# Layer norms and first products of a graph-attention layer moved into the attention steps before it, a settling arm in two parts, and logits copied in another order

## What was changed

- The layer norms behind step two run pair by pair on VectorE inside the step (`norm_1`, `norm_2`, `rectify`), with the inverse root on GpSimd (`scale`) in place of ScalarE's square root over the whole array; z and x of a pair are loaded by a small DMA. The residual h is added on PE, in step one's projection.
- PE turns the new h of a pair and multiplies it with W and with W a, in new events of the slots (`flip`, `wh`, `dst`), with one more round of slots at the end of step two. The whole-array part behind step two is gone. The row of d scores is made from DRAM for the first 14 pairs, and on PE for the last ones.
- `settle` first tests each tile of a pair by itself; only an open tile goes into `search`, and equal values at the border are told apart by a replacement of up to eight values. It makes the two last passes itself, and `keep` stands in the other arm.
- Both halves of the next pair's first logits are copied at the head of a VectorE step, and PE makes the second half in slot 10 in place of 13.
- FEW is 24.0 in place of 20.0 and BUMP 1.6 in place of 2.0 (the estimate of the border for rows with few values above it).

The core of the diff:

```diff
-FEW = 20.0
-BUMP = 2.0
+FEW = 24.0
+BUMP = 1.6
...
             if g + 2 < NP and s == 3:
                 yield ("form", G + 2, 0)
-            if g >= 2 and s == 5:
+            if 2 <= g < NP + 2 and s == 5:
                 yield ("norm", G - 2, 0)
-            if g >= 2 and s == 7:
+            if 2 <= g < NP + 2 and s == 7:
                 yield ("out", G - 2, 0)
             if g >= 2 and n == 0 and s == 9:
                 yield ("q", G - 2, 0)
+            if g >= 3 and n == 1 and s == 9:
+                yield ("flip", G - 3, 0)
+            if g >= 3 and n == 1 and s == 11:
+                yield ("wh", G - 3, 0)
+            if g >= NP + 1 and n == 1 and s == 11:
+                yield ("dst", G - 3, 0)
         for n_ in range(STEPS):
             for g_ in range(2):
                 ring["form", NP * n_ + g_, 0] = len(ring)
-            for g_ in range(NP + 2):
+            for g_ in range(NP + 2 + n_):
                 for s_ in range(16):
...
+            def load_zx(f):
+                if f == 0:
+                    sp.wait_ge(lg_full, 2 * NT)
+                    sp.wait_ge(z_store, 16 * NP)
+                else:
+                    sp.wait_ge(x2_store, 16 * f)
+                    sp.wait_ge(ln_done, f)
+                sp.dma_start(zh_in, z_dram[0, f]).then_inc(zx_load, 16)
+                sp.dma_start(x_in, x_v[:, 2 * f:2 * f + 2, :]).then_inc(zx_load, 16)
+            def store_x2(f):
+                sp.wait_ge(x2_ready, f + 1)
+                sp.dma_start(x2_dram[2 * f:2 * f + 2].rearrange("t p d -> p t d"), x_in).then_inc(x2_store, 16)
+            def store_wh(f):
+                sp.wait_ge(tp_out, ring["wh", NP + f, 0] + 1)
+                sp.dma_start(z_dram[0, f], h2_new).then_inc(wh_store, 16)
+                if f < NP - 2:
+                    sp.dma_start(q_dram[0, f, 0, :].rearrange("(j p) -> p j", p=P), ends[:, 2 * f:2 * f + 2, 1],
+                                 allow_slow_non_contiguous=True).then_inc(ends_store, 16)
...
+                    if g >= 3 and n == 1:
+                        store_x2(g - 3)
+                        load_zx(g - 2)
                     if has_a:
                         load_adj(2 * G - 1, 0)
                     if g >= 2 and n == 0 and g - 2 < NP - 1:
...
+            def scale(f, ready, done):
+                pool.wait_ge(ready, f + 1)
+                pl.tensor_tensor(ln_r[:], ln_v[:], half_minus[:], ALU.pow)
+                pl.drain()
+                pl.tensor_tensor(ln_t[:], ln_r[:], ln_r[:], ALU.mult)
+                pl.drain()
+                pl.tensor_tensor(ln_t[:], ln_t[:], ln_v[:], ALU.mult)
+                pl.drain()
+                pl.tensor_scalar(ln_t[:], ln_t[:], -0.5, 1.5, ALU.mult, ALU.add)
+                pl.drain()
+                pl.tensor_tensor(ln_r[:], ln_r[:], ln_t[:], ALU.mult).then_inc(done, 1)
             for n in range(STEPS):
                 moments(NP * n)
                 moments(NP * n + 1)
-                for g in range(-1, NP - 1):
+                for g in range(-1, NP + 2 + n):
                     G = NP * n + g
+                    if n and g >= 3:
+                        scale(g - 3, spread_2, scale_2)
+                    if g + 1 >= NP:
+                        if n and g < NP + 2:
+                            scale(g - 2, spread_1, scale_1)
+                        continue
...
             def settle(G, tiles):
                 for j in range(2):
+                    v.scalar_tensor_tensor(sel[:, j, :], cum[:, j, 0:TOP], need[:, j:j + 1], srt[:, j, 1:1 + TOP],
+                                           ALU.is_lt, ALU.mult)
+                v.tensor_scalar(try_t[:], vst[:], 8.5, None, ALU.mult)
+                v.memset(each, 0.0)
+                v.drain()
+                for j in range(2):
+                    v.scalar_tensor_tensor(drop[:, j, 0:TOP], sel[:, j, :], vst[:, j:j + 1], sel[:, j, :], ALU.is_le,
+                                           ALU.mult, accum_out=below[:, j:j + 1])
+                v.tensor_tensor(try_m[:], srt[:, :, 1 + TOP], vst[:], ALU.is_ge)
+                v.drain()
+                v.tensor_tensor(open_row[:, :, 2], below[:], try_t[:], ALU.is_gt)
+                v.drain()
+                v.tensor_tensor(open_row[:, :, 2], open_row[:, :, 2], try_m[:], ALU.max)
+                for j in range(2):
+                    v.max(last_kept[:, j, :], drop[:, j, 0:TOP])
+                v.drain()
+                v.tensor_reduce(each[:, :, 0], open_row[:], AX.X, ALU.max)
+                to_search = any_row_of_each()
+                for j in range(2):
+                    with v.If(to_search[j] != 0):
+                        search(G, tiles[j], j)
+                for j in range(2):
+                    v.match_replace(w_buf[:, 0:N], last_kept[:, j, :], tiles[j], 2.0)
                     v.drain()
+                    v.scalar_tensor_tensor(tiles[j], w_buf[:, 0:N], vst[:, j:j + 1], tiles[j], ALU.is_gt, ALU.mult
+                                           ).then_inc(e_kept, 1)
                     v.drain()
+            def search(G, tile, j):
+                one, k = slice(j, j + 1), 2 * (G % 2) + j
+                border_t, inv, goal = hi[:, k:k + 1], irho[:, k:k + 1], tgt[:, k:k + 1]
...
+                v.scalar_tensor_tensor(w_buf[:, 0:N], tile, cur[:, 0, one], tile, ALU.is_gt, ALU.mult,
+                                       accum_out=cur[:, 1, one])
...
+                take_off(tile, j, goal)
+                v.memset(vst[:, one], 0.0)
+                v.drain()
...
+            def spread(src, done):
+                v.tensor_reduce(ln_m[:], src, AX.X, ALU.add)
+                v.drain()
+                v.tensor_scalar(ln_m[:], ln_m[:], 1.0 / D, None, ALU.mult)
+                v.drain()
+                v.tensor_tensor(zh_in, src, ln_m[:].unsqueeze(2).to_broadcast([P, 2, D]), ALU.subtract)
+                v.drain()
+                for j in range(2):
+                    v.scalar_tensor_tensor(w_buf[:, N - 2 * D + D * j:N - D + D * j], zh_in[:, j, :], 1.0, zh_in[:, j, :], ALU.mult, ALU.mult,
+                                           accum_out=ln_v[:, j:j + 1])
+                v.drain()
+                v.tensor_scalar(ln_v[:], ln_v[:], 1.0 / D, LN_EPS, ALU.mult, ALU.add).then_inc(done, 1)
+            def norm_1(f):
+                dve.wait_ge(tp_out, ring["out", NP + f, 0] + 1)
+                dve.wait_ge(zx_load, 32 * (f + 1))
+                if f == 0:
+                    dve.wait_ge(s_gb, 32)
+                v.tensor_tensor(zh_in, zh_in, z_out[:], ALU.add)
+                v.tensor_tensor(x_in, x_in, b_sb.unsqueeze(1).to_broadcast([P, 2, D]), ALU.add)
+                v.drain()
+                spread(zh_in, spread_1)
+            def norm_2(f):
+                dve.wait_ge(scale_1, f + 1)
+                for j in range(2):
+                    v.scalar_tensor_tensor(zh_in[:, j, :], zh_in[:, j, :], ln_r[:, j:j + 1], g_sb, ALU.mult, ALU.mult)
+                v.drain()
+                v.tensor_tensor(x_in, x_in, zh_in, ALU.add).then_inc(x2_ready, 1)
+                v.drain()
+                spread(x_in, spread_2)
+            def rectify(f):
+                dve.wait_ge(scale_2, f + 1)
+                if f:
+                    dve.wait_ge(wh_store, 16 * f)
+                v.scalar_tensor_tensor(h2_new, zh_in, 0.0, ln_r[:].unsqueeze(2).to_broadcast([P, 2, D]), ALU.max, ALU.mult
+                                       ).then_inc(ln_done, 1)
             for n in range(STEPS):
                 k_sums(n)
...
                 take_in(first[1], 0)
                 take_in(first[1], 1)
                 squares(NP * n + 1)
-                for g in range(NP + 2):
+                for g in range(NP + 2 + n):
                     G = NP * n + g
                     here, there = [tile_no(n, g, j) for j in range(2)], [tile_no(n, g + 1, j) for j in range(2)]
                     new = g + 1 < NP
-                    if g >= 2:
+                    if 2 <= g < NP + 2:
                         recips(2 * (G - 2))
                     if g < NP:
                         if new:
                             take_in(there[0], 0)
+                            take_in(there[0], 1)
                         under(here[0])
-                        if new:
-                            take_in(there[0], 1)
                         nearest(here[0])
+                        if n and g >= 3:
+                            norm_2(g - 3)
                         if new:
                             take_in(there[1], 0)
                         under(here[1])
                         if new:
                             take_in(there[1], 1)
-                    if g >= 2:
+                    if g >= NP and n:
+                        norm_2(g - 3)
+                        rectify(g - 3)
+                    if n and g == NP + 1:
+                        dve.wait_ge(d_load, 16)
+                        v.tensor_scalar(d_02[:, 0:FAR], d_1[:, 0:FAR], 0.2, None, ALU.mult)
```

(115 more changed lines are left out.)

263 lines of the change are left out of this document (122 added, 141 removed).

## The program it belongs to

```python
h = jnp.maximum(_layernorm(x), 0.0)
Z = 0; Xf = Xa = h                      # R = rows of (adj + I), normalized
for n in range(2):
    A = _top_p_attention(Xa, W1, W2, W3)   # q = Xa W1' W2', k = Xa W3', softmax(q k'), top-p 0.9
    Xf = R @ Xf
    Xa = A @ Xa
    Z = Z + Xf @ U1[n].T + Xa @ U2[n].T
x = x + _layernorm(h + Z) * ln_g + ln_b
h = jnp.maximum(_layernorm(x), 0.0)
Wh = h @ W
e = leaky_relu((Wh @ a[:128])[:, None] + (Wh @ a[128:])[None, :], 0.2)
e = where((adj > 0) | eye, e, -9e15)
x = x + softmax(e, axis=1) @ Wh
```

## The kernel as it stood

| | before |
|---|---|
| median of three runs | 2699.59 us (2698.91 to 2704.72) |
| profiled execution, time / span | 2707.6 us / 2705.8 us |
| PE busy | 2050.1 us (76%) |
| VectorE (DVE) busy | 2088.5 us (77%) |
| ScalarE (ACT) busy | 1864.6 us (69%) |
| GpSimd (POOL) busy | 718.9 us (27%) |
| chain that ended last, largest shares | PE 32%, ACT 21%, DVE 21%, issue 11%, DVE's sequencer 9% |
| granted TensorE clock, mean | 0.894 |

### Its profile

How to read it: one execution, slowest core, us unless ns; L and a number is a source line. 1 busy time by engine, 2 the same in 40 slices (tenths; PEclk the granted TensorE clock), 3 DMA queues, 4 the chain that set the end, 5 groups by cost and what they waited for, 6 DMA issues and landing times.

```text
span 2705.8 us, 43495 instructions
## 1 busy us (share of the span) xinstructions
PE 2050.1 (76%) x15432; PEld 1789.2 (66%) x15432; DVE 2088.5 (77%) x3633; ACT 1864.6 (69%) x2902; POOL 718.9 (27%) x1363
## 2 busy tenths in 40 slices
PE   3569999998769994487864884885888905699988
PEld 1258877887658882276743774774777903689888
DVE  3598888888898812987798878878877254999996
ACT  3687887888657735998855896887798302566665
POOL 0143333334223201332343324333332000111110
PEclk9789999999989996699877997998899957899999
DMA  3012222232212340022211221221222352545542
GB/s 89 35 36 90 94 93 87 86 96 82 85 53 85 101 135 21 3 83 67 67 49 51 70 80 51 67 80 55 67 65 81 98 159 64 190 174 194 190 174 75
DMA packets 68043, 238.32 MB, mean 88 GB/s; under 512 B 6864, under 2 KB 44240, under 8 KB 47312
## 3 DMA queue, kind: packets, MB, share of 16 engines
q1 hardware_dynamic: 66640, 234.22, 26.1%
q10 hardware_dynamic: 1152, 1.05, 0.2%
HBM read 220.69 MB, written 14.55 MB: 87 GB/s over the span
## 4 chain that ended last, share of the span: by engine, by line
PE 32%; ACT 21%; DVE 21%; issue 11%; DVEq 9%; ACTq 4%; DMA 1%; SPq 1%; POOL 0%; POOLq 0%
PE ps_lg L1319 5%; PE ps_tp L1358 5%; DVE e_ring L1238 5%; ACT unread L680 4%; PE ps_r L1383 4%; PE ps_r L1368 4%; DVEq L1248 4%; PE ps_a L1368 4%; ACT e_ring L647 4%; PE ps_a L1383 4%; ACT at_ring L752 2%; DVEq L1044 2%; ACTq L732 2%; DVE w_buf L1113 2%; DVE xf_nat L1229 2%
## 5 line engine op out<-in xcount | busy, mean ns | idle before, releaser
L752 ACT COPY at_ring<-ps_tp 128x512 f32<-128x512 f32 x512 | 288.3, 579 | 344.7 <-PE ps_tp L1358 340.7
L1319 PE MATMUL ps_lg<-k_t,q_cur 64*128 64x512 f32 x1024 | 289.8, 689 | 270.3 <-DVE e_ring L989 254.8
L680 ACT ACTIVATE unread<-e_ring,minus,rate 128x4096 uint8<-128x4096 f32 x108 | 410.8, 3804 | 4.8 <-issue 0.3
L1358 PE MATMUL ps_tp<-ident,e_ring 128*128 128x128 f32 x1728 | 281.4, 288 | 108.5 <-ACT at_ring L752 108.5
L1319 PEld LDWEIGHTS ps_lg<-k_t,q_cur 64*128 64x128 f32 x1024 | 98.1, 206 | 374.1 <-DVE e_ring L989 256.5
L1057 DVE MAX8 cand<-w_buf 128x8 f32<-128x256 f32 x1024 | 340.1, 415 | 0.1
L1050 DVE SCALAR_TENSOR_TENSOR w_buf<-e_ring,hi 128x4096 f32<-128x4096 f32 x54 | 242.2, 4485 | 121.9 <-ACT hi L743 114.6
L989 DVE TENSOR_SCALAR_CACHE_REDUCE e_ring<-ps_lg 128x2048 f32<-128x2048 f32 x108 | 247.5, 2292 | 110.0 <-PE ps_lg L1319 103.9
L1358 PEld LDWEIGHTS ps_tp<-ident,e_ring 128*128 128x128 f32 x1728 | 206.2, 147 | 180.9 <-ACT at_ring L752 142.4
L1151 DVE SCALAR_TENSOR_TENSOR e_ring<-e_ring,vst 128x4096 f32<-128x4096 f32 x54 | 240.3, 4483 | 69.5 <-issue 69.5
L499 POOL TENSOR_SCALAR tgt<-zrow 128x1 f32<-128x1 f32 x64 | 107.4, 1678 | 698.2 <-ACT e_ring L647 572.3
(11 more groups left out here) (322 smaller groups left out, 4814.8 us busy)
## 6 DMA issues: line engine op xcount, KB each, us to landing
adj_ring<-in_adjt SPq DMA_DIRECT2D x128, 1024.0 KB, 5.1
adj_ring<-in_adj SPq DMA_DIRECT2D x16, 2048.0 KB, 7.7
e_ring<-in_adj SPq DMA_DIRECT2D x16, 2048.0 KB, 7.9
q_cur<-q_scratch SPq DMA_DIRECT2D x64, 64.0 KB, 2.7
z_scratch<-z_out SPq DMA_DIRECT2D x32, 128.0 KB, 3.6
e_ring<-z_scratch SPq DMA_DIRECT2D x2, 2048.0 KB, 16.6
x_scratch<-h_nat SPq DMA_DIRECT2D x1, 2048.0 KB, 8.6
x_scratch<-e_ring SPq DMA_DIRECT2D x1, 2048.0 KB, 13.9
```

The source lines that it names most:

```text
L680: sc.activation(unread[:], exps_of(T), (ACT.Relu, ACT.Sign)[kind], bias=minus1[:], scale=rate[:, k:k + 1], accum_out=sums[:, k, kind:kind ...
L752: sc.copy(at_ring[:, i % 4, :], ps_tp[:, use % 2, :]).then_inc(tp_out, 1)
L1319: mm = t_.matmul(ps_lg[:, u, 512 * c:512 * c + 512], q_cur[rows, g % 2, P * j:P * j + P], k_t[rows, col:col + 512], start=True, stop=True)
L1358: mm = t_.transpose(bank[:, P * i:P * i + P], exps_of(T)[:, P * blk:P * blk + P], ident[:])
```

## Measured

Run time went up by 0.55%.

| | before | after |
|---|---|---|
| median | 2699.21 us (5 runs) | 2714.17 us (2712.40 to 2718.76, 5 runs) |
| ratio to before | 1 | 1.0055 (95% interval 1.004 to 1.007) |
| span of the profiled execution | 2705.8 us | 2710.6 us |
| border value of step one's last pair | 936.3 us | 981.4 us |
| border value of step two's last pair | 2099.8 us | 2182.6 us |

The kernel became slower by half a per cent, where 6% less was forecast. The table shows that the parts went opposite ways. From step two's last border to the softmax it is 203.2 us before and 127.7 us after, so 75.5 us were gained there. But that border comes 82.8 us later, and already step one, which holds none of the layer norms, ends 45.1 us later. The profiled execution of the kernel before took 2707.6 us, 8.4 us more than its median, so a difference taken from its trace can be too large by some us.

A forecast was written before the change was run, and what follows sets the result against it. Inside step two no engine is full, each pair of tiles running round a loop of waits; behind it VectorE alone sets the end. 2700 - 113 + 25 - 10 - 70 = about 2530 us, range 2440 to 2605.

The forecast's parts named there:

- The step of the prediction that failed: Inside the step-two loop: the first-logits copies move into VectorE's idle time, saving 10 us.
- The first term: Behind step two: some 138 us of serial stretch, waits and scaling replaced by the last pair's 22 to 28 us chain, saving about 113.
- The second term: Inside step two's loop: norms pair by pair take 5 to 7 us a pair, mostly hidden in VectorE's idle time; +25 us.
- The third term: Settling arm: equal values settle with about 12 us extra, only needy tiles are searched at the old cost; -70 us.
- The rival named: Norm steps, GpSimd scaling and queued adjacency loads lengthen pairs by 8 us or more, ten more open; near 2760 us; slower 0.05.

## Looking back

### Why the prediction was wrong

**The main cause: the new order of the logits, which was counted as a gain of 10 us, costs 144 us.** With its two edits undone and all else of the change kept, the kernel took 2569.92 us against 2714.17; with these two edits alone put into the kernel before, that took 2793.95 us against 2699.3. So 95 us is what they cost by themselves, and some 50 more come only together with the rest of the change. The change copies both halves of the next pair's first logits at the head of VectorE's step, and has PE make the second half in slot 10 in place of 13. The step of the prediction that failed reads "The first-logits copies move into that idle time: -10 us". VectorE did have idle time before its border pass (121.9 us over the whole kernel before), but the copy moved there needs logits that PE can only write once the first half has been copied out of the same PSUM area, and that copy is made only when VectorE has ended the pair before. Two waits came of it:

- PE reaches slot 10 before VectorE has ended its pair. In the changed kernel it stood up to 8.7 us there, 81.3 us in the 700 us of step one looked at, with the turns and products of slots 10 to 12 ready behind. With the second half in slot 13 those run first, and this wait is gone (with both edits undone) or 26.4 us (with the slot alone put back). With VectorE's old order but slot 10 kept, this wait was 81.9 us and the pairs of step one still took 58.2 us, against 52.4 before.
- VectorE makes no border pass until PE has made the second half. With slot 13 but both copies at the head of the step, it stood 59.1 us in the same stretch, and a pair took 54.9 us.

Undoing one edit alone gained 48.5 us (slot) or 28.4 us (order), undoing both gained 144.3: with one undone, one of the two waits stays, as above.

**The clock followed.** In one pair followed through, the granted clock was 1.00 of full speed while PE worked (540 to 553 us), 0.79 while it stood for the copy (553 to 561.8), 0.63 in the 4.2 us behind, which hold the logits, and 1.00 again from 566 us on. Part of that time was at the lower of the two levels, 1.2 GHz in place of 2.4. PE made this half of the logits in 3.50 us, against 1.99 us where it had not waited. Over 200 to 900 us the granted clock was 0.94, 0.98 with both edits undone and 0.96 in the kernel before; the logits took a mean of 763 ns an instruction, 696 with both undone and 689 before. This comes on top of the waits. The Trainium skill, page "TensorE: Matmul & The Clock Gate", section "What's actually happening", says of this gate that "the default state is throttled, and activity releases the throttle". The trace agrees: the clock fell where PE stood and was back at 1.00 once it had worked again.

**The first term, 113 us for the stretch behind step two, held for the part it looked at and missed what stands ahead of it.** The prediction took the stretch from the last pair's reciprocals to the softmax and put a chain of 22 to 28 us in its place. With the logits order put back it is 27.5 us from these reciprocals (2141.37 us) to the first exponents (2168.82 us), after 140.8 in the kernel before (2162.20 to 2303.00 us): 113 us less. But the prediction took it as given that the reciprocals come as soon as before. They came 98.1 us behind the last border, after 62.4. So the whole way from that border to the softmax fell from 203.2 to 125.5 us, and 77.7 us were saved; in the change as it was, 75.5. The part that a run explains is a DMA on the path that had not been counted: the d scores of 14 pairs go through DRAM, VectorE stood 23.58 us for them (24.69 in the change as it was), and the last pair's reciprocals, sums and norms stood behind. With this scaling moved behind the last norm, the kernel took 14.9 us less, and the way was 111.3 us. The reciprocals then still came 75.2 us behind the border. Why that is 13 us later than before stays open. Ahead of them VectorE stands some 26 us for the last pair but one, whose norm needs what ScalarE copies out, and no run changed this.

**The second term, 25 us for the norms inside the loop, was right in kind and too high.** With the logits order put back, step two up to its last border, without its four settling pairs, took 820 us, after 811 before, although VectorE now makes the norms between the pairs: about 10 us. The idle time was even larger than the prediction had it: it shared 179 us among 16 pairs, 11 us each, but the 850 us looked at hold 12 or 13 pairs, so it was some 14 us each.

**The third term, 70 us for the settling arm, came out in its sum, in part by luck.** Again with the logits order put back: the settling pair of step one (87.6 us before, 52.4 after) no longer settles, under FEW and BUMP as they now are; three pairs of step two went from 87.9, 88.5 and 88.2 us to 69.9, 69.9 and 73.3; and one, in which a tile is still searched and then also passes through the new replacement, went from 88.2 to 99.6. Together that is 75.3 us less. The prediction had half of the five pairs relieved of 35 to 40 us each and the searched ones at the old price. Its price of 12 us for equal values was near: such a pair took 8 to 11 us more than the next pair that did not settle. But four became cheaper, three of them by only 15 to 19 us, and the searched one 11.4 us dearer. That FEW and BUMP, the constants of the border estimate, did the first follows from a comparison: the pair settles in both kernels that have the old constants and in none that has the new ones. The constants were not tried alone. Up to the last border of step one only 26 us were gained, though this pair alone gave 35; no run shows where the other 9 went.

**The rival named, longer pairs through the norms and the adjacency loads behind their stores, and ten more open pairs, did not come true by itself.** Four pairs settled after the change and five before it. Between 1300 and 2050 us PE waited 33.2 us for adjacency in the changed kernel, and 24.5 us with VectorE's order alone put back. With only the slot put back to 13 it was 2.7 us, and with both edits undone 6.3, the stores untouched each time. The kernel before had no such wait, with or without the two logits edits. So the late loads needed both the new stores and loads and slot 10, and they may be a part of the 50 us or so that the logits order costs only together with the rest; what they cost in time was not separated. The slower end came mainly by another way, which the prediction had counted as a gain.

### What to carry to other kernels

Idle time in front of an instruction is not free for any other work: before moving an operation into it, follow what that operation waits for, and what its producer must in turn wait for. Where two engines hand one PSUM area to and fro, a request placed earlier in PE's program held up the ready work behind it: here three slots later was worth 48.5 us by itself. So put it where what it waits for is already done. A bundle of changes should be timed part by part: here a loss of 144 us hid gains of 129 (2699.21 us before, 2569.92 with the loss taken out).

### What the runs showed of the hardware that was not expected

Undoing two harmful edits together was worth more than the sum of undoing each alone: 144.3 us against 48.5 + 28.4. Small stores can take long to land, and the same store can differ much between kernels that hardly differ: storing a pair's x (128 KB) took a median of 8.0 us in the changed kernel, 7.3 with VectorE's order alone put back, 5.2 with both logits edits undone, and 1.8 with only the slot put back. A store of z of the same size took 1.7 or 1.8 us in all four. The store itself and its place in the program were the same in all four, so it is what runs beside it that differs; which part of that was not tried.
